# An experts' stage with its biases by six matmuls, its row weights spread two chunks at a time, and a ring of eight packed slots

## What was changed

- Route phase: one more transpose turns the table of owners (39 chunks by 8 experts, ones and zeros) into 8 x 39, and VectorE copies it to SBUF as `whose`.
- Biases: one transfer at the start brings all experts' biases with the experts on 8 partitions; six matmuls with `whose` give the biases of all chunks in a bank of PSUM, and one copy brings them to SBUF, where ScalarE waits for them once. The transfer per chunk goes.
- Weights: one transfer spreads two chunks' packed weights; it is issued at every odd chunk, for the pair that began three chunks before.
- The packed slots in HBM are eight, not four; the spread slots stay eight.

```diff
--- before.py
+++ after.py
@@ -1340,13 +1340,14 @@
                 dve.tensor_reduce(slot[K, 1:2], name[K].rearrange("p a e -> p (a e)"), AX.X, ALU.add)
                 ch.link(dve.tensor_reduce(slot[K, 0:1], origin[K].rearrange("p a e -> p (a e)"), AX.X, ALU.add))
                 ch.link(dve.tensor_scalar(idle[K], upto[K, 1, E - 1:E], lane[K, 0:1], float(E * RG), ALU.is_le, ALU.mult))
+                ch.link(dve.tensor_tensor(own[:, :], mask[K, 0, :], mask[K, 1, :], ALU.add))
                 dve.tensor_tensor(slot[K, 0:1], slot[K, 0:1], idle[K], ALU.add).then_inc(slot_ready, 1)
-                ch.link(dve.tensor_tensor(own[:, :], mask[K, 0, :], mask[K, 1, :], ALU.add))
                 ch.link(dve.tensor_copy(g.owns[:, :].rearrange("p (a e) -> p a e", a=3)[:, :, 0:E],
                                         own[:, :].unsqueeze(1).to_broadcast([NCK, 3, E])))
                 dve.wait_ge(slot_done, 1)
                 dve.tensor_copy(g.start[:, :], ps[0:1, 0, 0:NCK])
                 dve.tensor_copy(g.owner[:, :], ps[0:1, 1, 0:NCK])
+                dve.tensor_copy(g.whose[:, :], ps[0:E, 1, P:P + NCK])
 
             for n in range(2):
                 add(n)
@@ -1506,8 +1507,8 @@
                 ins.then_inc(it_done, 1)
             pe.wait_ge(slot_ready, 1)
             for a in range(2):
-                ins = pe.transpose(ps[0:1, a, 0:NCK], slot[0:NCK, a:a + 1], g.ident[0:NCK, 0:NCK])
-            ins.then_inc(slot_done, 1)
+                pe.transpose(ps[0:1, a, 0:NCK], slot[0:NCK, a:a + 1], g.ident[0:NCK, 0:NCK])
+            pe.transpose(ps[0:E, 1, P:P + NCK], own[0:NCK, :], g.ident[0:NCK, 0:NCK]).then_inc(slot_done, 1)
 
 
 def phase_experts(nc, g):
@@ -1525,11 +1526,11 @@
 
         ps = g.ps
         XB = 6
-        WB = 8
-        NPK = 4
-        LAG = 2
-        bias = sb("bias", [P, NCK, 3, KT])
-        wb = sb("wb", [P, WB, CX])
+        NW = 8
+        LAG = 3
+        bias = sb("bias", [P, 3, KT, NCK])
+        ball = sb("ball", [E, P, 3, KT])
+        wb = sb("wb", [P, NW, CX])
         xr = sb("xr", [P, XB, TPX, C], I32)
         xt = sb("xt", [P, 2, 2 * KT, CX], F16)
         id16 = sb("id16", [P, P], F16)
@@ -1544,10 +1545,10 @@
         vhi = sb("vhi", [VROWS, NB, C], BF16)
         vmid = sb("vmid", [VROWS, NB, C], BF16)
         id_ready, turned, xt_ready = sem("id_ready"), sem("turned"), sem("xt_ready")
-        b_ld = [sem(f"b_ld{x}") for x in range(2)]
+        b_ld, b_done, b_ready = sem("b_ld"), sem("b_done"), sem("b_ready")
         x_ld = [sem(f"x_ld{x}") for x in range(XB)]
-        wb_ld = [sem(f"wb_ld{x}") for x in range(WB)]
-        packed = [sem(f"packed{j}") for j in range(NPK)]
+        wb_ld = [sem(f"wb_ld{x}") for x in range(NW // 2)]
+        packed = [sem(f"packed{j}") for j in range(NW)]
         ready = [sem(f"ready{l}") for l in range(3)]
         high = [sem(f"high{l}") for l in range(2)]
         act_h = [sem(f"act_h{l}") for l in range(2)]
@@ -1571,38 +1572,34 @@
 
         @block.sync
         def _(sp):
-            def spread(cc):
-                if cc >= WB:
-                    sp.wait_ge(dve_v, cc - WB + 1)
-                sp.wait_ge(packed[cc % NPK], 16 * (cc // NPK + 1))
-                sp.dma_start(wb[:, cc % WB, :], g.d_ws[cc % NPK:cc % NPK + 1, :].bitcast(F32).to_broadcast([P, CX]))\
-                  .then_inc(wb_ld[cc % WB], 16)
-
-            def rows_of(cc):
-                at = sp.value_load(g.start[0:1, cc:cc + 1], min_val=0, max_val=E * RG)
-                return g.d_rows[bass.ds(at, CX), :]
-
+            def spread(p):
+                c0, n = 2 * p, min(2, NCK - 2 * p)
+                if c0 >= NW:
+                    sp.wait_ge(dve_v, c0 - NW + 2)
+                for cc in range(c0, c0 + n):
+                    sp.wait_ge(packed[cc % NW], 16 * (cc // NW + 1))
+                a = c0 % NW
+                sp.dma_start(wb[:, a:a + n, :], g.d_ws[a:a + n, :].rearrange("a n -> (a n)").unsqueeze(0).bitcast(F32)
+                             .to_broadcast([P, n * CX])).then_inc(wb_ld[p % (NW // 2)], 16)
+
+            sp.dma_start(ball[:, :, :, :], g.i["b"]).then_inc(b_ld, 16)
             for cc in range(NCK):
                 x = cc % XB
-                e = sp.value_load(g.owner[0:1, cc:cc + 1], min_val=0, max_val=E - 1)
-                rows = rows_of(cc)
-                if cc >= 2:
-                    sp.wait_ge(b_ld[cc % 2], 16 * (cc // 2))
-                sp.dma_start(bias[:, cc], g.i["b"][bass.ds(e, 1)].rearrange("e p l k -> p (e l) k"))\
-                  .then_inc(b_ld[cc % 2], 16)
+                at = sp.value_load(g.start[0:1, cc:cc + 1], min_val=0, max_val=E * RG)
+                rows = g.d_rows[bass.ds(at, CX), :]
                 if cc >= XB:
                     sp.wait_ge(turned, cc - XB + 1)
                 if cc == SURE:
                     sp.wait_ge(again, 16 * NT)
                 sp.dma_start(xr[:, x], rows[:, 0:C].rearrange("(t p) c -> p t c", p=P)).then_inc(x_ld[x], 16)
-                if cc >= NPK:
-                    sp.wait_ge(wb_ld[(cc - NPK) % WB], 16 * ((cc - NPK) // WB + 1))
-                sp.dma_start(g.d_ws[cc % NPK].unsqueeze(1), rows[:, C:C + 1], allow_slow_non_contiguous=True)\
-                  .then_inc(packed[cc % NPK], 16)
-                if cc >= LAG:
-                    spread(cc - LAG)
-            for cc in range(NCK - LAG, NCK):
-                spread(cc)
+                if cc >= NW:
+                    sp.wait_ge(wb_ld[cc // 2 % (NW // 2)], 16 * (cc // NW))
+                sp.dma_start(g.d_ws[cc % NW].unsqueeze(1), rows[:, C:C + 1], allow_slow_non_contiguous=True)\
+                  .then_inc(packed[cc % NW], 16)
+                if cc % 2 and cc >= LAG:
+                    spread((cc - LAG) // 2)
+            for p in range((NCK - LAG) // 2, -(-NCK // 2)):
+                spread(p)
 
         @block.gpsimd
         def _(pool):
@@ -1621,6 +1618,14 @@
                     for t in range(TPX):
                         ins = pe.transpose(turning(cc)[:, k, t * P:(t + 1) * P], rows[:, t, k * P:(k + 1) * P], id16[:, :])
                 ins.then_inc(turned, 1)
+
+            def biases():
+                pe.wait_ge(b_ld, 16)
+                for l in range(3):
+                    for k in range(KT):
+                        ins = pe.matmul(ps[:, NBANK - 1, (l * KT + k) * NCK:(l * KT + k + 1) * NCK], ball[:, :, l, k],
+                                        g.whose[:, :], start=True, stop=True)
+                ins.then_inc(b_done, 1)
 
             pe.wait_ge(id_ready, 1)
             turn(0)
@@ -1635,6 +1640,10 @@
                 else:
                     pe.wait_ge(dve_h[l - 1], cc + 1)
                     xh, xl = hh[l - 1][:, cc % 2], hl[l - 1][:, cc % 2]
+                if n == 0:
+                    biases()
+                if n == NBANK - 1:
+                    pe.wait_ge(b_ready, 1)
                 if n >= NBANK:
                     m, was = SEQ[n - NBANK]
                     pe.wait_ge(act_h[m] if m < 2 else act_y, was + 1)
@@ -1670,26 +1679,29 @@
                     if not 0 <= cc < NCK:
                         continue
                     act.wait_ge(ready[l], cc + 1)
-                    if l == 0:
-                        act.wait_ge(b_ld[cc % 2], 16 * (cc // 2 + 1))
+                    if l == 0 and cc == 0:
+                        act.wait_ge(b_ready, 1)
                     if l < 2:
                         if cc:
                             act.wait_ge(dve_h[l], cc)
                         for o in range(KT):
                             ins = act.activation(hf[l][:, o, :], out(l, cc)[:, o, :], ACT.Relu,
-                                                 bias=bias[:, cc, l, o:o + 1])
+                                                 bias=bias[:, l, o, cc:cc + 1])
                         ins.then_inc(act_h[l], 1)
                     else:
                         if cc >= 2:
                             act.wait_ge(dve_v, cc - 1)
                         for o in range(KT):
                             ins = act.activation(y[:, cc % 2, o, :], out(l, cc)[:, o, :], ACT.Relu,
-                                                 bias=bias[:, cc, l, o:o + 1])
+                                                 bias=bias[:, l, o, cc:cc + 1])
                         ins.then_inc(act_y, 1)
 
         @block.vector
         def _(dve):
             dve.tensor_copy(id16[:, :], g.ident[:, :]).then_inc(id_ready, 1)
+            dve.wait_ge(b_done, 1)
+            dve.tensor_copy(bias[:, :, :, :].rearrange("p l k n -> p (l k n)"), ps[:, NBANK - 1, 0:3 * KT * NCK])\
+               .then_inc(b_ready, 1)
             for s in range(NCK + 2):
                 for l in range(2):
                     cc = s - l
@@ -1704,11 +1716,11 @@
                 cc = s - 2
                 if 0 <= cc < NCK:
                     dve.wait_ge(act_y, cc + 1)
-                    dve.wait_ge(wb_ld[cc % WB], 16 * (cc // WB + 1))
```

(6 more changed lines are left out.)

## The program it belongs to

```python
logits = jnp.einsum('bsd,de->bse', x, gate_w) + gate_b
probs = jax.nn.softmax(logits, axis=1)
vals, idx = jax.lax.top_k(probs, 2)
h = jax.nn.relu(jnp.einsum('bsd,edo->ebso', x, w1) + b1[:, None, None, :])
h = jax.nn.relu(jnp.einsum('ebso,eop->ebsp', h, w2) + b2[:, None, None, :])
y = jax.nn.relu(jnp.einsum('ebso,eop->ebsp', h, w3) + b3[:, None, None, :])
onehot = jax.nn.one_hot(idx, 8, dtype=x.dtype)
w_tok = jnp.einsum('bske,bsk->bse', onehot, vals)
ind = onehot.max(axis=2)
v = jnp.einsum('ebso,bse->eo', y, w_tok)
out = jnp.einsum('bse,eo->bso', ind, v)
```

## Baseline

| | us |
|---|---|
| median of 3 runs | 1763.32 (1762.1 to 1764.32) |
| the profiled execution, its own time | 1761.57 |
| its span in the trace | 1759.8 |
| TensorE busy (matmuls) | 1539.7 (87%) |
| VectorE busy | 1160.8 (66%) |
| ScalarE busy | 896.9 (51%) |
| GpSimd busy | 448.5 (25%) |

### Profiler output for the unedited kernel

The page is one execution under the profiler, slowest core; times in us unless marked ns, Lnnn a source line. Parts: engine busy times, 40 slices in busy tenths (PEclk is TensorE's granted clock), DMA queues, the critical chain, the costliest instruction groups (busy, mean ns, idle before and its releaser), DMA issues. The chain is left out here.

```text
span 1759.8 us, 33080 instructions
## 1 busy us (share of the span) xinstructions
PE 1539.7 (87%) x12052; PEld 822.8 (47%) x12052; DVE 1160.8 (66%) x3278; ACT 896.9 (51%) x1274; POOL 448.5 (25%) x649
## 2 busy tenths in 40 slices
PE   6994989999999999999999967726888868888998
PEld 5541233333333333334333325425767745666776
DVE  3765888888798887988888605833555567111675
ACT  2430446666666666666666752424666635211453
POOL 2381546442121111212112123176000002700011
PEclk9995789999999999999999998957999979999899
DMA  8368523624215150340511014429767601785011
GB/s 305 114 191 228 140 99 102 167 100 84 91 43 115 61 123 34 70 117 38 117 64 64 33 62 159 164 99 163 75 73 69 75 7 41 281 285 179 13 37 48
DMA packets 108369, 190.54 MB, mean 108 GB/s; under 512 B 27788, under 2 KB 76684, under 8 KB 102964
## 3 DMA queue, kind: packets, MB, share of 16 engines
q1 hardware_dynamic: 88740, 113.28, 27.6%
q0 software_dynamic: 16816, 71.54, 12.0%
q10 hardware_dynamic: 2656, 3.62, 0.6%
HBM read 107.48 MB, written 80.80 MB: 107 GB/s over the span
## 5 line engine op out<-in xcount | busy, mean ns | idle before, releaser
L999 ACT ACTIVATE at_pr<-ps 128x1024 f32<-128x1024 f32 (+3 forms) x640 | 540.9, 893 | 291.0 <-PE ps L961 288.4
L1035 DVE TENSOR_REDUCE at_mx<-ps 128x1 f32<-128x512 f32 x768 | 483.6, 684 | 81.6 <-PE ps L901 79.9
L961 PE MATMUL ps<-bq,bk 64*128 64x512 f16 (+3 forms) x1280 | 291.7, 348 | 0.0
L1032 DVE CUSTOM_DVE_ANT_0 at_seen<-ps,later 128x384 bf16<-128x384 f32 (+3 forms) x512 | 229.1, 487 | 21.6 <-PE ps L901 21.3
L818 POOL TENSOR_SCALAR_AFFINE_SELECT at_pr<-at_pr 128x256 f32<-128x256 f32 x256 | 102.7, 406 | 432.4 <-ACT at_pr L999 429.2
L957 PE MATMUL ps<-sqk 64*128 64x512 f16 (+3 forms) x1280 | 209.5, 350 | 1.5 <-DMA sqk<-at_mr 0.7
L957 PE MATMUL ps<-at_sqk 64*128 64x512 f16 (+3 forms) x1280 | 204.5, 348 | 1.5 <-ACT at_pr L999 1.3
L901 PE MATMUL ps<-sqk 64*128 64x512 f16 (+3 forms) x640 | 177.5, 377 | 25.7 <-DVE at_mx L1035 13.2
L901 PE MATMUL ps<-at_sqk 64*128 64x512 f16 (+3 forms) x640 | 163.4, 353 | 4.1 <-DVE at_mx L1035 3.7
L939 PE MATMUL ps<-at_pr,at_vl 128*32 128x512 f32 (+3 forms) x1280 | 150.0, 540 | 1.8 <-POOL at_pr L818 1.6
L939 PE MATMUL ps<-at_pr,vl 128*32 128x512 f32 (+3 forms) x1280 | 150.3, 541 | 0.1
(11 more groups left out here) (295 smaller groups left out, 2250.5 us busy)
## 6 DMA issues: line engine op xcount, KB each, us to landing
d_rows<-at_nil POOLq DMA_DIRECT2D x31, 1064.5 KB
mi_tz<-d_z SPq DMA_DIRECT2D x32, 1024.0 KB, 7.0
ex_xr<-d_rows SPq DMA_DIRECT2D x39, 256.0 KB
d_va<-st_va SPq DMA_DIRECT2D x8, 1024.0 KB, 4.3
d_o<-at_oc POOLq DMA_DIRECT2D x32, 256.0 KB, 2.4
at_pw<-in_w POOLq DMA_DIRECT2D x24, 256.0 KB, 3.4
d_w<-at_ph POOLq DMA_DIRECT2D x24, 256.0 KB, 2.4
exw<-d_w SPq DMA_DIRECT2D x8, 768.0 KB, 13.1
```

What stands on the lines that cost most here:

```text
L961: ins = pe.matmul(ps[:, 2 * f + r, off:CH], g.bk[half[r], b, k], g.bq[half[r], b, q], start=False, stop=True)
L999: act.activation(pr[:, n % 2, f, :, off:CH], ps[:, 2 * f:2 * f + 2, off:CH], ACT.Exp, scale=INV_SCALE).then_inc(exp_done[f], 1)
L1032: ins = dve.tensor_tensor_reduce(seen[:, turn, r, 0:n], src, g.later[:, CH - n:CH], 1.0, LOWEST, ALU.add, ALU.max, dst)
L1035: ins = dve.tensor_reduce(dst, src, AX.X, ALU.max)
```

## Forecast, written ahead of the run

The prediction took the transfer queue's round trip through four packed slots to bound the experts' chunks, then TensorE; 31 us for steady chunks, plus 2, less 3, gave 30 us: 1763.3 to 1733 us, range 1723 to 1747.

## Timing with the edit

The kernel now needs 1.6% less time.

The kernel after takes 1730.74 us (median of 4 runs, 1730.19 to 1737.35) beside 1762.71 us before (4 runs, 1754.53 to 1764.32): a ratio of 0.9837, 95% interval 0.9808 to 0.9865. The ratio is taken over all the runs and is not that of the two medians: the medians differ by 32.0 us, the ratio stands for 28.7. The forecast was 1733 us, 1723 to 1747. Run again on another chip, the kernel after took 1735.91 us beside 1762.21, a ratio of 0.9846.

A forecast was written before the change was run, and what follows sets the result against it.

The forecast's parts named there:

- The load of the transfers as what sets the pace: Rival, experts' stage: transfers, busy 0.70, set 5.57 us per chunk, deeper ring only lengthens their queue; 1768 us; slower 0.03.
- TensorE sets the pace afterwards: Experts' stage after the change: TensorE bounds the 29 steady chunks at 4.38 to 4.6 us each.
- the steady chunks: Chunks 9 to 38 of the experts' stage: 127 to 133 us, 28 to 34 us less; 31 in the sum.
- waits that follow: TensorE, steady chunks: waits after the transposes' 20.8 us wait for rows add more; no separate size given.
- The slots as the main part: Experts' transfer queue: four slots and lag two allow two chunk periods per round trip, holding it 44.3 us; change gives five or so.
- The queue would run six chunks ahead: Queue issuing the experts' transfers: once freed, it can run the full six chunks ahead of TensorE.
- Little ahead of chunk 9: Start of the experts' stage: chunk 9's rows wait for the last scatter, to about 1236 us; 0 to 4 us less.
- The feared wait of VectorE for the spread of chunks 6 and 7: Start of the experts' stage: that spread now stands behind the scatter and may hold VectorE 1 to 2 us.
- the costs at the start: Experts' start: bias matmuls, copy and ScalarE's first wait under 2 us, VectorE's possible wait 1 to 2; 3 us in the sum.

## Review

### Why the prediction was right, and where it wasn't

**The cause.** The kernel became some 30 us faster (1762.71 to 1730.74 us by medians, a ratio of 0.9837) because the queue that issues the experts' transfers stopped holding TensorE. For each chunk of 256 rows this queue loads the rows, packs their 256 weights into a slot in HBM, and some chunks later (the lag) spreads a slot to all partitions. Before, a slot could be written again only when the spread that read it had landed, and with four slots and a lag of two chunks that gave the landing two chunk periods; the queue waited 44.3 us for it (37.8 of them from chunk 9 on), and the next chunk's rows stood behind. TensorE waited 20.8 us for rows from chunk 9 on, and a chunk took 5.57 us. After, it waits 1.1 us for rows and a chunk takes 4.64 us; over 29 chunks that is 161.64 - 134.58 = 27.1 us (21.8 by the trace of a second execution, with 4.82 us per chunk). With eight slots and a lag of three chunks alone, every transfer as before, the kernel took 1738.93 us, 0.9854 of the time before; the whole change gave 0.9837, and 0.9846 when it was run again. What shows that it is a round trip: the same four slots with the lag raised to three, so that only one period is left for the landing, took 1867.87 us with the transfers busy for only 0.52 of the time; a spread lands 7.5 us after its issue there, and a chunk takes 8.54.

**The load of the transfers as what sets the pace: rightly held unlikely.** The forecast named it as the strongest way to lose, with 1768 us. The busy share of the transfers doesn't follow the time: the kernel after was at 0.81 from 1245 to 1300 us with TensorE busy throughout, and a version with eight slots, the biases by matmuls and single spreads was at 0.86 from chunk 9 to 38 and still took only 1737.05 us (0.9853), while four slots and a lag of three ran at 0.52 and took 106 us more than the kernel before.

**TensorE sets the pace afterwards: right in the main.** The period forecast was 4.38 to 4.6 us, from the stretch before in which rows were in time. Seven chunks of the kernel after take 30.63 us, 4.38 each. The mean is 4.64, and 4.82 in the second execution, both above the range. So the term that was mis-sized is the steady chunks': 28 to 34 us less were forecast, 27.1 and 21.8 were measured. The waits for rows make up 19.7 of the 27.1 us (20.8 less 1.1); 7.4 are busy time of TensorE for nearly the same matmuls (137.81 to 130.38 us), which the forecast had only as waits that follow; other idle time evens out. Of the 7.6 us above 29 x 4.38 in the first trace, 5.6 lie in one chunk that took 10.00 us, with a pause of TensorE that no transfer of rows explains.

**The slots as the main part: right, as the only one of weight: wrong.** The reading gave the loop through the slots as the cause and named the load of the transfers only as the way to lose. Eight slots alone took 1743.84 us (0.9891): by the ratios 19 of 29 us. The wait moved to the packings, 30.1 us within the lag of two. The rest comes from any of three things on top of the eight slots: a lag of three (0.9854), the bias transfers' going (0.9853), or both with pairs (0.9837 and 0.9846). They don't add up, since TensorE's own 4.38 us lie below. Each of these intervals is 0.003 or so either way, 5 us, so the three can't be ranked. The bias matmuls alone gave 0.9944, about 10 us, and the bias transfers put back beside eight slots cost about as much (1742.6 us, 0.9896).

**The queue would run six chunks ahead: wrong, at no cost.** It waits 75.5 us for packings and only 2.0 us for TensorE to free a rows slot (7.2 in the second execution). From 1248.22 to 1271.69 us, three pairs, it needs 3.91 us per chunk against TensorE's 4.38, so it gains on it slowly. With a lag of five it did run ahead (33.8 us of waits for TensorE), and the ratio was 0.9849.

**Little ahead of chunk 9: right.** Forecast were 0 to 4 us less for the first nine chunks, less up to 3 of costs; measured were 1.2 us more. GpSimd issues 64 indirect transfers for the scatter, one every 1.27 us with only three gaps of 2 to 3.5 us, and the rows of chunk 9 wait for the last. That landed 6 us earlier, with a phase that began 4.1 us earlier (the queue went on at 1230.37 us, before at 1236.42), but the rows issued then were used only at 1238.12. The six bias matmuls take 2.86 us of TensorE there; put ahead of the first chunk, they left the time at 1732.57 us, 0.9844, the same. The feared wait of VectorE for the spread of chunks 6 and 7 doesn't appear among VectorE's waits from 1186 to 1250 us; the second execution has 0.6 us of it.

**Where part of the fit is luck.** The profiled run after starts the experts' transposes 4.1 us earlier (1186.47 and 1190.61), at least half of it ahead of any changed instruction. Without that the two traces would differ by 27 us, not 31. The steady chunks were overestimated and the costs at the start about right, so 1733 against 1730.74 is closer than the terms were. On another chip the same kernel took 1735.91 us beside 1762.21, 26 us less where 30 were forecast. The chance of 0.93 went to faster, and the kernel is faster clear of the noise; but the forecast itself was for 1.7%, so if less than 2% is called the same, forecast and result are both the same, which the chances didn't allow for.

**What stays open.** Whether the bias transfers cost through the shared transfer engines or through their place in SyncE's queue. Issued by ScalarE on another queue they still cost 3.6 us by medians and 6.5 by ratios (0.9883 beside 0.9846 on the same chip), so the place in SyncE's queue may not be all of it. Their busy time is small, though: 1.7% of the engines' time from chunk 9 to 38, about 2.4 us, and in the one trace of that version the steady chunks take 140.5 us beside 139.9. The Trainium skill (DMA: Bandwidth & Descriptors, Issuing engines are not separate DMA queues) says that queues of different issuing engines share the same transfer engines; the sign of this run agrees, but its intervals overlap.

### What to carry to other kernels

When a queue issues a chain of transfers per tile (pack to HBM, spread back, reload), write down for each buffer slot how many tile periods its round trip is allowed: slots less lag for the reader, lag for the writer. Compare that with the landing times; one period more for the landing gave 14 us here (five slots, 1747.67 in place of 1761.23 us), and one less cost 106. A lag moved without the slots turns a help into a loss. Once the loop is open, the busy share of the transfers is a poor guide: versions at 0.69 and 0.86 came within 3 us of each other here. Dropping one small transfer of four per tile gave 9 to 10 us, though such transfers took only 1.7% of the engines' time. When the compute engine's own period is reached, more depth brings nothing that could be measured (a lag of five: 0.9849, three: 0.9846).

### What was not expected of the hardware

**The same bytes took less of the engines' time, and this goes with the pairs.** From chunk 9 on the kernel before moves 11.86 MB in 24213 packets and the kernel after 11.85 MB in 17967, and the same bytes take 135 us at a busy share of 0.69 in place of 163 at 0.70, which is 114 and 93 us of the engines' time, 18% less:

```profile
DMA packets 24213, 11.86 MB, mean 73 GB/s; under 512 B 13008, under 2 KB 24191, under 8 KB 24191
```

```profile
DMA packets 17967, 11.85 MB, mean 88 GB/s; under 512 B 8608, under 2 KB 16025, under 8 KB 17946
```

The first line is of the kernel before, the second of the kernel after, each for its own stretch from chunk 9 on. Most of the small packets left are the packed weights, 256 elements of 4 bytes per chunk. The Trainium skill (DMA: Bandwidth & Descriptors, Rules for kernel authors) says that a strided last dimension becomes one descriptor per element; the count agrees: 27 packings are issued in this stretch and a few more are under way when it begins, and 27 to 30 of them x 256 are 6912 to 7680 of the 8608 packets under 512 B.

The bias transfers, with their many small packets, are not the main part of the difference. With eight slots, the biases by matmuls and single spreads of 128 KB, the stretch from chunk 9 on looks like this, first its load, then its packets:

```profile
1242.00:1380.00 138.00, 130.40 (x1275) 115.13 (x1273) 87.34 (x232) 99.65 (x203) 0.00 (x0) 0.99 0.86 87
```

```profile
DMA packets 20269, 11.99 MB, mean 87 GB/s; under 512 B 8854, under 2 KB 20248, under 8 KB 20248
```

That is 0.86 x 138 = 119 us of the engines' time, no less than the kernel before with its 4000 packets more. By the same product the seven traces with single spreads, the kernel before among them, have 110 to 129 us, and the five with pairs of 256 KB and no bias transfers 92 to 100; with pairs and the bias transfers put back it is 106 and 100. What makes one spread of two chunks so much cheaper than two spreads is not shown; its packets lie between 2 and 8 KB, where all other data go in packets below 2 KB.

**TensorE stops at one place of the program, and at times elsewhere.** In three kernels with the same TensorE program up to there or nearly (after, with bias matmuls earlier, and with single spreads) the last of chunk 27's eight transposes comes late, after a wait for nothing that the profile shows: 2.95, 1.57 and 1.58 us, and 0.60 us in the second execution of the kernel after. The timelines of TensorE, first of the kernel after:

```profile
1317.98 0.55 PE L1619 MATMUL ps<-ex_id,ex_xr 128*128 128x128 f16 x7
1321.48 0.23 PE L1619 MATMUL ps<-ex_id,ex_xr 128*128 128x128 f16 x1 [2.95 <-issue]
```

then of the kernel with the bias matmuls earlier:

```profile
1325.93 0.55 PE L1619 MATMUL ps<-ex_id,ex_xr 128*128 128x128 f16 x7
1328.06 0.22 PE L1619 MATMUL ps<-ex_id,ex_xr 128*128 128x128 f16 x1 [1.57 <-issue]
```

then of the one with single spreads:

```profile
1328.21 0.55 PE L1616 MATMUL ps<-ex_id,ex_xr 128*128 128x128 f16 x7
1330.34 0.23 PE L1616 MATMUL ps<-ex_id,ex_xr 128*128 128x128 f16 x1 [1.58 <-issue]
```

After the longest of these, 2.95 us, the granted clock of 1322 to 1326 us was 0.62 on average, so mostly the lower of its two levels (1.2 and 2.4 GHz), after 1.00 up to the pause; that chunk took 10.00 us in place of 4.38, of which the pause is just over half. The longest such pause of all is in another place, in the kernel with the scatter earlier:

```profile
1296.87 0.58 PE L1656 MATMUL ps<-ex_hh,exw 128*128 128x256 f16 x2 [4.16 <-issue]
```

A fetch of instructions would fit. A transfer of 16 KB on a queue that the profile names "instruction" starts 2.4 to 5.6 us before each of these five pauses ends; but such transfers come every 6 to 18 us in all of these traces, mostly with no pause behind them, so the cause is not shown.

**The scatter between runs.** The kernel before took 1745 to 1772 us over all groups of runs, and two executions of one kernel can differ by 10 us (1726.14 and 1737.03 for the kernel after on one chip). On one chip the kernel before took 1750.06 us by its median, on the others 1760 to 1763. So a difference of 3 us between two of these versions can't be told by five runs each, and times are compared only beside the kernel before on the same chip.
